# Three half tiles for the routed output and one tile for the gathered token rows, in the expert stage of a convolution and mixture-of-experts layer

### Which function is being tuned?

```python
x = x + conv_block(layernorm(x), w_in, w_out, conv_w, conv_b, D)
h = layernorm(x)
# the FFN: 8 experts of inner width 1024, the top 2 for each token,
# and a shared expert of inner width 4096
probs = softmax(h @ w_gate)
topk_w, topk_ids = top_k(probs, 2)
topk_w = topk_w / sum(topk_w, axis=-1, keepdims=True)
combine = sum(topk_w[..., None] * one_hot(topk_ids, 8), axis=1)
gu = einsum('th,ehf->etf', h, w_gate_up)
eo = einsum('eti,eih->eth', silu_and_mul(gu), w_down)
routed = einsum('te,eth->th', combine, eo)
shared = silu_and_mul(h @ w_sh_gate_up) @ w_sh_down
return x + routed + shared
```

### What was edited?

The routed output no longer has one tile of 8 KB a partition (ysb, two halves) but three half tiles of 4 KB. Half c of block j goes to tile (2j + c) % 3, so a copy waits for the add of three halves before: half 0 for the second add of block j - 2, half 1 for the first add of block j - 1. The third half tile takes the place of the second tile of gathered rows. Those now have one tile, and the gather of block j + 1 is issued once the transposes of block j are done, in GpSimd's program where the gather of block j + 2 stood. The last block's output still goes to ysl.

```diff
--- before.py
+++ after.py
@@ -142,11 +142,11 @@
         sgu = [at("sgu%d" % i, [128, 512], BF16, RY + 16 * KB + KB * i) for i in range(2)]
         ab = [at("ab%d" % i, [128, 1024], BF16, RY + 18 * KB + 2 * KB * i) for i in range(NAB)]
         xrd = [at("xrd%d" % i, [128, 1024], F32, RY + 4 * KB * i) for i in range(4)]
-        ysb = at("ysb", [128, D], F32, RY)
+        ysb = [at("ysb%d" % i, [128, 1024], F32, RY + (4 * i if i < 2 else 12) * KB) for i in range(3)]
         act = at("act", [128, IM], BF16, RY + 8 * KB)
         actT = at("actT", [128, IM], BF16, RY + 10 * KB)
 
-        xg = [at("xg%d" % i, [128, D], BF16, RY + (16 - 4 * i) * KB) for i in range(2)]
+        xg = at("xg", [128, D], BF16, RY + 16 * KB)
 
         ysl = at("ysl", [128, D], F32, R1)
         xgT = at("xgT", [128, D], BF16, RY + 20 * KB)
@@ -292,7 +292,7 @@
         s_o = [sem("out_stored%d" % i) for i in range(4)]
 
         s_cv = sem("expert_weights_converted")
-        s_xg = [sem("token_rows_in%d" % i) for i in range(2)]
+        s_xg = sem("token_rows_in")
         s_wp = [[sem("expert_piece%d_%d" % (s, i)) for i in range(NPC)] for s in range(2)]
         p_g = sem("pe_expert_gate_up")
         a_rs = sem("act_expert_silu")
@@ -323,6 +323,19 @@
 
         def xk(k, a, n):
             return xs(xT, k)[:, a:a + n]
+
+        def y_half(j, c):
+            o = (c % 2) * 512
+            if j == NB - 1:
+                return ysl[:, c * 512:(c + 1) * 512]
+            return ysb[(2 * j + c // 2) % 3][:, o:o + 512]
+
+        def y_free(e, j, c):
+            if j < NB - 1:
+                if c < 2 and j >= 2:
+                    e.wait_ge(s_y[1], 16 * (j - 1))
+                if c >= 2 and j >= 1:
+                    e.wait_ge(s_y[0], 16 * j)
 
         def pairs_of(slot, upto, n):
 
@@ -498,16 +511,16 @@
 
             def tx(j):
                 n0, n1 = pb0_tx(j), PB1_R + j
-                t.wait_ge(s_xg[j % 2], 16 * (j // 2 + 1))
+                t.wait_ge(s_xg, 16 * (j + 1))
                 t.wait_ge(v_t0, n0)
                 for i in range(8):
                     ins = t.transpose(pb[0][:, i * 128:(i + 1) * 128],
-                                      xg[j % 2][:, i * 128:(i + 1) * 128], ident[:])
+                                      xg[:, i * 128:(i + 1) * 128], ident[:])
                 ins.then_inc(p_t0, 1)
                 t.wait_ge(a_t1, n1)
                 for i in range(8):
                     ins = t.transpose(pb[1][:, i * 128:(i + 1) * 128],
-                                      xg[j % 2][:, (8 + i) * 128:(9 + i) * 128], ident[:])
+                                      xg[:, (8 + i) * 128:(9 + i) * 128], ident[:])
                 ins.then_inc(p_t1, 1)
 
             for q in range(2):
@@ -869,10 +882,8 @@
 
             def y_out(j, c):
                 v.wait_ge(p_y, 4 * j + c + 1)
-                dst = ysb if j < NB - 1 else ysl
-                if 0 < j < NB - 1:
-                    v.wait_ge(s_y[c // 2], 16 * j)
-                v.tensor_copy(dst[:, c * 512:(c + 1) * 512], p[4][:]).then_inc(v_y, 1)
+                y_free(v, j, c)
+                v.tensor_copy(y_half(j, c), p[4][:]).then_inc(v_y, 1)
 
             v.wait_ge(s_mt, 16)
 
@@ -1018,12 +1029,11 @@
                 if j:
                     for c in (1, 3):
                         a.wait_ge(p_y, 4 * (j - 1) + c + 1)
-                        if j >= 2:
-                            a.wait_ge(s_y[c // 2], 16 * (j - 1))
-                        a.copy(ysb[:, c * 512:(c + 1) * 512], p[5][:]).then_inc(a_y, 1)
+                        y_free(a, j - 1, c)
+                        a.copy(y_half(j - 1, c), p[5][:]).then_inc(a_y, 1)
             for c in (1, 3):
                 a.wait_ge(p_y, 4 * (NB - 1) + c + 1)
-                a.copy(ysl[:, c * 512:(c + 1) * 512], p[5][:]).then_inc(a_y, 1)
+                a.copy(y_half(NB - 1, c), p[5][:]).then_inc(a_y, 1)
 
 
         @block.gpsimd
@@ -1171,13 +1181,13 @@
             def rows(j):
                 L = pos[j][1]
                 g.indirect_dma_start(
-                    xg[j % 2][:], None, x2_h,
-                    bass.IndirectOffsetOnAxis(meta[:, 2 * L:2 * L + 1], 0)).then_inc(s_xg[j % 2], 16)
+                    xg[:], None, x2_h,
+                    bass.IndirectOffsetOnAxis(meta[:, 2 * L:2 * L + 1], 0)).then_inc(s_xg, 16)
 
             def add_y(j, c):
 
                 L = pos[j][1]
-                src = ysb if j < NB - 1 else ysl
+                src = ysl[:, c * 1024:(c + 1) * 1024] if j == NB - 1 else ysb[(2 * j + c) % 3][:]
                 g.wait_ge(v_y, 2 * j + c + 1)
                 g.wait_ge(a_y, 2 * j + c + 1)
                 if j:
@@ -1185,7 +1195,7 @@
                 g.indirect_dma_start(
                     out_h.rearrange("r (h d) -> (r h) d", h=2),
                     bass.IndirectOffsetOnAxis(idy[:, c * NB + L:c * NB + L + 1], 0),
-                    src[:, c * 1024:(c + 1) * 1024], None, compute_op=ALU.add).then_inc(s_y[c], 16)
+                    src, None, compute_op=ALU.add).then_inc(s_y[c], 16)
 
             for k in range(8):
                 g.wait_ge(p_d, 4 * k + 2)
@@ -1206,14 +1216,13 @@
             piece(2, 0)
             for i in range(4):
                 g.wait_ge(s_o[i], 16 * 8)
-            rows(1)
             g.wait_ge(v_li, 2)
             for j in range(NB):
                 n = next_in_stream(j)
                 m = next_in_stream(j - 1) if j else None
-                if j + 2 < NB:
+                if j + 1 < NB:
                     g.wait_ge(p_t1, PB1_R + j + 1)
-                    rows(j + 2)
+                    rows(j + 1)
                 if n is not None:
                     for i in range(3):
                         g.wait_ge(p_g, 4 * j + i + 1)
```

### What does the profiler show before the change?

How to read it: one execution, slowest core, us unless ns; L and a number is a source line. 1 busy time by engine, 2 the same in 40 slices (tenths; PEclk the granted TensorE clock), 3 DMA queues, 4 the chain that set the end, 5 groups by cost and what they waited for, 6 DMA issues and landing times.

```text
span 3637.5 us, 46964 instructions; the slowest of 8 cores (3605.5 to 3637.5 us)
## 1 busy us (share of the span) xinstructions
PE 3555.3 (98%) x18010; PEld 1697.8 (47%) x18010; DVE 967.0 (27%) x1784; ACT 539.7 (15%) x758; POOL 604.2 (17%) x770
## 2 busy tenths in 40 slices
PE   5999999999999999999999999999999989999998
PEld 3555555455444444444444444444444444444444
DVE  6755555555300332200001100001111111111111
ACT  4422222222100111000000000000001111111111
POOL 3200000000000111010110000000004434444443
PEclk9999999999999999999999999999999999999999
DMA  8399777899588998689999999567957786949557
GB/s 242 53 136 136 112 112 108 132 146 139 152 205 224 251 260 102 94 111 118 109 118 116 139 157 145 154 188 209 231 156 200 170 244 152 253 82 285 133 85 188
DMA packets 208865, 576.99 MB, mean 159 GB/s; under 512 B 81027, under 2 KB 113923, under 8 KB 195587
## 3 DMA queue, kind: packets, MB, share of 16 engines
q0 software_dynamic: 100000, 363.52, 60.0%
q1 hardware_dynamic: 96294, 185.16, 17.6%
q10 hardware_dynamic: 12352, 25.31, 2.1%
HBM read 1027.31 MB, written 205.07 MB: 339 GB/s over the span
## 4 chain that ended last, share of the span: by engine, by line
PE 94%; DMA 3%; issue 1%; DVE 1%; another core or an unknown queue 0%; POOL 0%; ACT 0%; DVEq 0%; SPq 0%; POOLq 0%; ACTq 0%
PE p L557 13%; PE p L446 12%; PE p L532 12%; PE p L475 12%; PE p L468 12%; PE p L421 12%; PE p L413 9%; PE p L578 7%; PE p L404 1%; PE p L408 1%; DMA ring<-wi 1%; DMA xg<-x,meta 1%; DMA out<-ysb,idy 1%; PE pb L504 0%; PE pb L587 0%
## 5 line engine op out<-in xcount | busy, mean ns | idle before, releaser
L468 PE MATMUL p<-x2T,ring 128*128 128x512 bf16 x2048 | 465.4, 380 | 0.0
L475 PE MATMUL p<-x2T,ring 128*128 128x512 bf16 x2048 | 462.9, 379 | 1.5 <-DVE ab L756 1.5
L421 PE MATMUL p<-xT,ring 128*128 128x512 bf16 x2048 | 462.9, 379 | 0.0
L532 PE MATMUL p<-wd,ach 128*128 128x512 bf16 x2048 | 442.4, 379 | 0.0
L446 PE MATMUL p<-wo,hch 128*128 128x512 bf16 x2048 | 442.3, 379 | 0.0
L413 PE MATMUL p<-xT,ring 128*128 128x512 bf16 x1536 | 347.2, 379 | 1.8 <-ACT xT L908 1.8
L468 PEld LDWEIGHTS p<-x2T,ring 128*128 128x128 bf16 x2048 | 200.8, 98 | 243.0 <-issue 3.3
L475 PEld LDWEIGHTS p<-x2T,ring 128*128 128x128 bf16 x2048 | 200.4, 98 | 243.3 <-issue 1.9
L446 PEld LDWEIGHTS p<-wo,hch 128*128 128x128 bf16 x2048 | 200.3, 98 | 241.8 <-issue 0.4
L532 PEld LDWEIGHTS p<-wd,ach 128*128 128x128 bf16 x2048 | 200.3, 98 | 241.4
L421 PEld LDWEIGHTS p<-xT,ring 128*128 128x128 bf16 x2048 | 200.2, 98 | 234.6
(11 more groups left out here) (142 smaller groups left out, 2290.4 us busy)
## 6 DMA issues: line engine op xcount, KB each, us to landing
xwb<-xw POOLq DMA_DIRECT2D x42, 2048.0 KB
ring<-wi POOLq DMA_DIRECT2D x32, 1024.0 KB, 17.5
hch<-hd SPq DMA_DIRECT2D x16, 2048.0 KB, 9.0
ring<-su POOLq DMA_DIRECT2D x32, 1024.0 KB, 27.1
ach<-ad SPq DMA_DIRECT2D x16, 2048.0 KB, 10.2
xrb<-x SPq DMA_DIRECT2D x48, 512.0 KB, 6.8
xra<-x SPq DMA_DIRECT2D x16, 1024.0 KB, 18.7
hd<-hb SPq DMA_DIRECT2D x64, 256.0 KB, 14.0
```

The source lines that it names most:

```text
L421: ins = t.matmul(p[po + 1][:], w[:, (KD + k) * 128:(KD + k + 1) * 128], xk(k, 4 + c * 512, 512), start=k == 0, stop=k == KD - 1)
L468: ins = t.matmul(p[po][:], w[:, k * 128:(k + 1) * 128], xs(x2T, k)[:, c * 512:(c + 1) * 512], start=k == 0, stop=k == KD - 1)
L475: ins = t.matmul(p[po + 1][:], w[:, (KD + k) * 128:(KD + k + 1) * 128], xs(x2T, k)[:, c * 512:(c + 1) * 512], start=k == 0, stop=k == KD - 1)
L532: ins = t.matmul(p[idx % 4][:], ach[n % 2][:, f * 256 + (tt % 2) * 128:f * 256 + (tt % 2) * 128 + 128], w[:, f * 1024 + cc * 512:f * 1024 ...
```

### What were the times without the change?

| what | value |
|---|---|
| time, median of 3 | 3633.6 us (3630.58 to 3643.08) |
| the profiled execution's own time | 3639.03 us |
| its span, slowest core (core 7) | 3637.5 us |
| spans of the 8 cores | 3605.5 to 3637.5 us |
| TensorE busy | 3555.3 us (98%) |
| expert stage on core 7 | from about 2733 us to the end |
| indirect adds to the output (POOL, L1185) | x76, 1604 ns each |
| indirect piece loads (POOL, L1166) | x228, 1007 ns each |
| indirect gathers (POOL, L1173) | x38, 962 ns each |
| L875 DVE copies to ysb | x76, 691 ns each |
| L1023 ACT copies to ysb | x76, 587 ns each |

### What did the forecast say?

The prediction took TensorE's repeating 22.06 us block in the expert stage as its basis, with late gathers adding 90 us and ysb waits returning 19: 3634 + 90 - 19 = 3705 us, range 3665 to 3760.

### Faster or slower?

Change in run time: +4.9%.

The changed kernel takes 5% longer: the profiled execution took 3809.46 us and a further one 3819.41 us, against a median of 3633.07 us before. The ratio is 1.0492, with a 95% interval of 1.0471 to 1.0513. The same core took 3617.8 us before, when core 7 was the slowest.

A forecast was written before the change was run, and what follows sets the result against it.

The forecast's parts named there:

- The gather has 7 us and queues behind weight pieces: Expert stage: with one xg tile, the gather issued at 2912.36 serves transposes due at 2919.3, 7 us later, behind weight pieces.
- Up to 34 us of wait in a burst: Expert stage: TensorE would stand up to 34 us at the gather issued at 2912.36, which took 40.66 us before.
- A load costs two late gathers: Each expert weight load delays two gathers: one behind the fourth piece and the adds, one behind the two down pieces.
- One is 4 us late, the other 10, 14 in all: Gather behind fourth piece and adds about 4 us late, behind both down pieces 10 us; 13 to 14 us a load.
- the prediction's own paragraph on quiet blocks: Expert blocks in quiet slices (72 GB/s): two adds and a gather take about 10 us; 7 us suffice, nothing is lost.
- 6.5 loads: Expert stage: about 6.5 weight loads after the first blocks give 90 us of late gathers.
- Nearly all of the 19 us of ysb waits come back: Expert stage: three half tiles recover nearly all of TensorE's 19.0 us in three waits for VectorE's copies into ysb.
- +90 and -19: Expert stage terms: 90 us added by late gathers over about 6.5 loads, 19 us of ysb waits removed.

### Why the prediction missed: the direction and the main cause held, the sizes did not

**The main cause of the loss is the single tile of gathered rows.** With it the gather is issued about 7 us ahead of the transposes that need it, on a queue on which up to six weight pieces of 2 MB and two adds are ahead of it. With that part of the change alone the kernel took 3793.52 us (3772.28 to 3813.27) against 3629.89 us for the kernel before; with the whole change it took 3809.46 and 3819.41. With the new tiles kept and the gather issued some 14 us sooner it took 3626.33 us. With the new tiles, the late gather and no weights after those of the third block it took 3637.84 us. So it takes both: a short lead and a queue full of weights.

**"The gather has 7 us and queues behind weight pieces": right.** On core 5, the slowest after the change, one was issued at 2981.34 us for transposes due at 2988.2, and landed 16.89 us later, 0.9 us after the weight piece in front of it. TensorE waited 147.9 us in 17 waits. The Trainium skill says in "DMA: Bandwidth & Descriptors", section "Two DMAs through the same engine are not ordered", that within one queue of one DMA engine descriptors start in order. By that rule a small gather can't pass the large pieces, and the trace agrees: its landing fell from 13 to 21 us in the stalls to a median of 4.3 us with the pieces emptied. No run tells this order apart from the pieces' share of the bandwidth; the landings 0.9 us apart speak for the order.

**"Up to 34 us of wait in a burst": wrong.** The figure was read from a gather that took 40.66 us when both streams loaded experts at once. After the change the longest wait is 11.7 us on core 5 and 21.3 us on any core. I read this as follows, from the trace and without a run of its own: the backlog of 40 us could build up because TensorE went on freeing buffers for more pieces while the queue was behind. With a stall at each late gather the queue is all but empty when TensorE goes on: over the 11 us after each of the sixteen long stalls of core 5 it moved 0 to 10 GB/s, where after the two long ysb stalls of core 7 in the kernel before it moved 386 and 429. So the new wait seems to brake what feeds its own backlog.

**"A load costs two late gathers": right. "One is 4 us late, the other 10, 14 in all": mis-sized.** (A load is the six pieces, 12.6 MB, of one expert's weights.) With the weights of one load only, two waits of 9.88 and 10.50 us were left on the slowest core. With the whole change sixteen waits of core 5 stand in eight pairs, one for each load: the first of a pair is 9.8 us on average, the second 8.7, together 18.5 us a load. So the wrong step was the first one, the gather behind the fourth gate-up piece, and the second was about right. In front of the first stand four pieces of 7 us, and the adds and gather of a block take about 10 us, by the slices of the kernel before in which no weights move. By this estimate, made afterwards, that is 38 us of work for a block of 22, so it lands 16 us after its issue and 9 us late, and 16.89 us was measured. A lateness of 4 us leaves only 5 us for the adds and the gather (28 + 5 - 22 - 7), though the 10 us stood in the prediction's own paragraph on quiet blocks.

**"6.5 loads": mis-sized.** There are eight: emptying all but the first took 88.0 MB off the queue, 7.0 loads of 12.6 MB. I left out the first one as if it were hidden, and it is not: with the later weights emptied it gave 16.7 to 20.4 us of wait on each core. Together, 6.5 loads of 14 us were forecast and eight of 18.5 us measured.

**The clock was not in the sum.** In the expert stage of core 5 the same 4665 matmuls kept TensorE busy for 897.09 us instead of 860.41, at a mean granted clock of 0.92 instead of 1.00. That is 36.7 us, or 2.3 us for each of the sixteen long waits. With the same tiles and the gather issued sooner the waits, the low clock and the extra busy time all went away on this core (860.09 us at 1.00). After 10.2 us without work eight transposes took 1.01 us and the next eight 0.85, where eight take 0.45 at the full granted clock. The Trainium skill says in "TensorE: Matmul & The Clock Gate", section "Part 1: The HAM clock gate", that the throttled state, 1.2 GHz, is the default and that activity releases it to 2.4 GHz. The trace agrees: 0.85 against 0.45 us is nearly the factor of two between these levels. The cost could have been foreseen from the trace before: core 7 was busy 866.18 us in this stage at a clock of 0.98, with 0.86 and 0.79 over the 11 us after its two long ysb stalls, and core 5, without such stalls, 860.41 at 1.00.

**"Nearly all of the 19 us of ysb waits come back": gone, but not as a gain, and not through the half tiles.** (These are waits of TensorE for the copies into ysb, which wait for the adds.) They are gone after the change, but they are also gone with the single tile of rows alone and ysb still one tile: it seems that the adds finish during the new stalls. Where the half tiles could act (gather issued earlier) the ysb waits of 19.0 us on core 7 turned into 16.5 us of waits for rows from the same bursts of weights. They were also never a cost of every core: before the change cores 0, 3, 4 and 6 had none, core 5 0.2 us. The half tiles without the single xg tile were not tried; there is no room for both.

Put together for core 5: +146.7 us of waits for rows, +36.7 us of clock, and +7.4 us ahead of the stage, which varies by itself, make 190.8 of the measured 190.1. The prediction had +90 and -19. From its 3705 us one comes to about 3809: 56.7 more of waits, 36.7 of clock, the 19 that core 5 never had to give back, 7.4 ahead of the stage, and 16 less because core 5 took 3617.8 us before and not 3634.

### What carries over to other kernels?

Price a buffer that is taken away by its lead: at what point of the issuer's program the refill goes out, what stands before it on the queue in the worst block, and when it is needed. A transfer's time read under a full queue is the time of the backlog; sum that backlog anew from the pieces, since a new stall also stops what fed it. Add the slow clock after each long stall of TensorE, here a quarter of the waits again. And where a small transfer must have one buffer, issue it right after the buffer is freed, ahead of the large ones: here that gave back all of the loss.

### What did the runs show of the hardware?

The price of a stall of TensorE in this stage is more than the stall: 147.9 us of waits came with 36.7 us of slower matmuls. A weight piece whose indices are out of bounds, but for at most one row, is nearly free to the queue behind it, but not to its issuer: with the later pieces emptied they landed in 2.4 to 3.1 us in the median on core 2, most slices of the stage moved only the 72 to 75 GB/s of adds and gathers, and GpSimd was still busy for about 1 us on each. A gather of 128 rows landed there in 4.3 us in the median; behind weight pieces the late ones of core 5, with the whole change, took 13.29 to 21.04 us.
